# End of layer 3: an added partition maximum in step 28, a preloaded Silu table, VectorE adding y, and tile 31 turned first

### What is the reference?

```python
for layer l in 0..3:                                  # x is (16, 256, 128), float32
    x = x + tanh(g_xattn[l]) * cross_attention_l(x, context)
    x = x + tanh(g_ffn[l])   * ffn_l(x)

# attention of layer 3: 16 heads of 64, 64 context rows per batch
dots = where(mask, (layernorm(x) @ Wq) @ k.T * scale, -inf)
x    = x + tanh(g) * (softmax(dots) @ v @ Wo + bo)

# ffn of layer 3
def act_fake_quant(x, clip):          # the maximum is over the whole tensor
    scale = sigmoid(clip) * max(abs(x)) / 127
    return clip_to(round(x / scale), -128, 127) * scale
def weight_fake_quant(w):             # the maximum is over each row
    scale = max(abs(w), axis=1) / 127
    return clip_to(round(w / scale), -128, 127) * scale
xq = act_fake_quant(x, clip_x)
h  = act_fake_quant(silu(xq @ q(w_gate).T) * (xq @ q(w_up).T), clip_down)
y  = h @ q(w_down).T                  # 352 inner columns; q is weight_fake_quant
x  = x + tanh(g_ffn[3]) * y
```

### What was edited?

In step 28 of layer 3 GpSimd takes a maximum over the partitions of the constant eps, written where the first real maximum is written later; the counts that wait on gmax_done move up by one. ScalarE loads the table of Silu in step 33. VectorE, not GpSimd, adds y to x. In step 31 TensorE turns the probabilities of tile 31 right behind the place of the scores, ahead of the transposes of the norms, the fillings and the drain's busy work; the function turn moves up unchanged.

```diff
--- before.py
+++ after.py
@@ -814,6 +814,8 @@
                         split_tokens(2, t - 32)
                     if a.l == 3 and 19 <= t < 28:
                         round_weights(t - 19)
+                    if a.l == 3 and t == 28:
+                        pool.partition_all_reduce(gmax[:, 0:1], eps[:, :], P, bass.bass_isa.ReduceOp.max).then_inc(s.gmax_done, 1)
 
                 return step
 
@@ -919,6 +921,7 @@
                 pool.wait_ge(s.amax_done, n + 1)
                 pool.partition_all_reduce(gmax[:, n:n + 1], amax1[:, n:n + 1], P, bass.bass_isa.ReduceOp.max).then_inc(s.gmax_done, 1)
 
+            pool.wait_ge(s.gmax_done, 1)
             over_partitions(0)
 
             for g in range(2, GROUPS):
@@ -926,13 +929,6 @@
                 done(pool, s.x_scaled, g)
                 pool.tensor_scalar(xg, xg, MAGIC + QMAX, MAGIC - QMAX - 1.0, ALU.min, ALU.max).then_inc(s.xq_clamped, 1)
             over_partitions(1)
-
-            def add_y(g, r):
-                n = 4 * group_at(3, g)
-                done(pool, s.y_mul, g)
-                pool.tensor_tensor(x[:, n:n + 4, :], y[:, r, :, :], x[:, n:n + 4, :], ALU.add).then_inc(s.y_done, 1)
-            for g in range(GROUPS):
-                add_y(g, g % 2)
 
 
         @block.scalar
@@ -1088,6 +1084,8 @@
                     filled(a.halves - 1)
                     if routed:
                         route_exponential(a.l, t)
+                    if a.l == 3 and t == TILES + 1:
+                        act.preload_act_table(ACT.Silu)
 
                 return step
 
@@ -1957,7 +1955,7 @@
             dve.wait_ge(s.xT2_evac, 4 * TILES)
             dve.wait_ge(s.amax_x_done, TILES)
             dve.tensor_reduce(amax1[:, 0:1], amax_x[:, :], AX.X, ALU.max).then_inc(s.amax_done, 1)
-            dve.wait_ge(s.gmax_done, 1)
+            dve.wait_ge(s.gmax_done, 2)
             q3(dve.tensor_tensor(sx[:, 0:1], gmax[:, 0:1], sig[:, 0:1], ALU.mult))
             q3(dve.reciprocal(sx[:, 1:2], sx[:, 0:1]))
             q3(dve.tensor_scalar(gscale[:, :], q_max[:, 0:6], sx[:, 0:1], None, ALU.mult))
@@ -1991,7 +1989,7 @@
             maximum(GROUPS - 1)
             dve.wait_ge(s.q3_step, 3 + GROUPS)
             dve.tensor_reduce(amax1[:, 1:2], amax[:, 0:GROUPS], AX.X, ALU.max).then_inc(s.amax_done, 1)
-            dve.wait_ge(s.gmax_done, 2)
+            dve.wait_ge(s.gmax_done, 3)
             q3 = link(dve, s.q3_step, [3 + GROUPS])
             q3(dve.tensor_tensor(sx[:, 2:3], gmax[:, 1:2], sig[:, 1:2], ALU.mult))
             q3(dve.reciprocal(sx[:, 3:4], sx[:, 2:3]))
@@ -2011,9 +2009,13 @@
             def scale_y(g):
                 r = g % 2
                 done(dve, s.down3_done, g)
-                done(dve, s.y_done, g - 2)
                 dve.tensor_tensor(y[:, r, :, :], PT[:, BANK * r:BANK * r + BANK].rearrange("p (t d) -> p t d", d=D),
                                   row_scale[:, :].unsqueeze(1).to_broadcast([P, 4, D]), ALU.mult).then_inc(s.y_mul, 1)
+
+            def add_y(g):
+                n = 4 * group_at(3, g)
+                done(dve, s.y_mul, g)
+                dve.tensor_tensor(x[:, n:n + 4, :], y[:, g % 2, :, :], x[:, n:n + 4, :], ALU.add).then_inc(s.y_done, 1)
 
             scale_h(0)
             for g in range(-2, GROUPS):
@@ -2023,6 +2025,8 @@
                     scale_y(g)
                 if g + 2 < GROUPS:
                     clamp_h(g + 2)
+                if g >= 0:
+                    add_y(g)
 
 
         @block.tensor
@@ -2107,6 +2111,17 @@
                 routed, rt0 = a.l in (1, 2), TILES * (a.l - 1)
 
                 def step(t, r, i, between=None):
+
+                    def turn(k):
+                        if a.small:
+                            pe.wait_ge(s.exp_done, a.tile0 + t + 1)
+                        else:
+                            pe.wait_ge(s.probs_done, a.soft0 + t + 1)
+                        done(pe, s.turned_evac, a.half0 + a.halves * (t - 1) + k)
+                        for c in range(4):
+                            o = BANK * k + P * c
+                            ins = pe.transpose(PT[:, o:o + P], probs[:, r, o:o + P], ident[:, :])
+                        ins.then_inc(s.turned, 1)
 
                     n = t + 2
                     if is_tile(n):
@@ -2135,6 +2150,10 @@
                                          mask_add[:, p, :].unsqueeze(1).to_broadcast([P, 8, KEYS]), start=False)
                         ins.then_inc(s.scores_done, 1)
 
+                    ahead = a.l == 3 and isinstance(t, int) and t == TILES - 1
+                    if ahead:
+                        for k in range(a.halves):
+                            turn(k)
                     if a.small:
                         done(pe, s.xT_evac, a.tile0 + min(t + 2, TILES - 1))
                         done(pe, s.xT2_evac, a.tile0 + max(min(t - 4, TILES - 1), -1))
@@ -2243,17 +2262,6 @@
                     if a.halves == 2 and not a.small:
                         fill(0)
 
-                    def turn(k):
-                        if a.small:
-                            pe.wait_ge(s.exp_done, a.tile0 + t + 1)
-                        else:
-                            pe.wait_ge(s.probs_done, a.soft0 + t + 1)
-                        done(pe, s.turned_evac, a.half0 + a.halves * (t - 1) + k)
-                        for c in range(4):
-                            o = BANK * k + P * c
-                            ins = pe.transpose(PT[:, o:o + P], probs[:, r, o:o + P], ident[:, :])
-                        ins.then_inc(s.turned, 1)
-
                     def output():
                         vb = 2 * i + r // 2
                         pe.wait_ge(s.v_evac, a.fill0 + a.halves * vb + a.halves)
@@ -2280,9 +2288,9 @@
                             keys1()
                         else:
                             keep_busy(WARM_DRAIN, S[0][:, 0:P] if a.l else S[1][:, 0:P])
-                    if is_tile(t):
+                    if is_tile(t) and not ahead:
                         turn(0)
-                    if is_tile(t) and a.halves == 2:
+                    if is_tile(t) and not ahead and a.halves == 2:
                         turn(1)
                     if a.small and is_tile(t + 3):
```

### What did one profiled run look like?

One profiled execution on the slowest core, in us unless ns is written; L12 is line 12 of the kernel. 1 busy time (PEld: TensorE's weight loads), 2 busy tenths in 40 slices (PEclk: granted clock), 3 DMA queues, 4 the chain that ended last, 5 costly groups with the idle time before them and its releaser, 6 DMA issues. The chain is left out here.

```text
span 1176.1 us, 23888 instructions
## 1 busy us (share of the span) xinstructions
PE 1058.7 (90%) x7426; PEld 764.0 (65%) x7426; DVE 902.1 (77%) x2320; ACT 571.4 (49%) x1236; POOL 638.8 (54%) x952
## 2 busy tenths in 40 slices
PE   6999887888998889999999997999999999999643
PEld 4666564555666679767677766779866666665413
DVE  3999966999997668677788876667667777777395
ACT  2555533555554335355555543235345555554564
POOL 2555553433254745288766778735146767776203
PEclk8999997999998899999999999999999999999865
DMA  7997020000000136300000000026200000000002
GB/s 198 386 400 294 1 83 1 1 2 2 4 27 24 35 83 172 114 23 21 20 21 20 26 19 30 28 63 169 67 13 19 19 21 19 18 6 1 1 0 71
DMA packets 71555, 74.16 MB, mean 63 GB/s; under 512 B 9866, under 2 KB 57492, under 8 KB 71316
## 3 DMA queue, kind: packets, MB, share of 16 engines
q1 hardware_dynamic: 65300, 60.13, 16.0%
q0 software_dynamic: 6144, 12.64, 3.7%
HBM read 26.97 MB, written 45.78 MB: 62 GB/s over the span
## 5 line engine op out<-in xcount | busy, mean ns | idle before, releaser
L1302 DVE TENSOR_REDUCE nmax<-S 128x16 f32<-128x1024 f32 (+1 forms) x128 | 139.3, 1088 | 83.9 <-PE S L2031 80.8
L785 POOL TENSOR_TENSOR arena<-arena,zinv 128x1024 f32<-128x1024 f32 (+1 forms) x96 | 154.9, 1613 | 65.0 <-DVE zinv L1394 64.3
L2031 PEld LDWEIGHTS OX<-arena,pT 128*128 128x128 f32 x1280 | 151.0, 192 | 45.4 <-issue 44.8
L2031 PE MATMUL OX<-arena,pT 128*128 128x128 f32 x1280 | 165.7, 281 | 5.6 <-ACT pT L1080 5.6
L2031 PE MATMUL S<-arena,xT 128*128 128x512 f32 (+1 forms) x320 | 160.2, 599 | 1.1 <-ACT arena L1050 0.8
L1080 ACT ACTIVATE pT<-PT 128x512 f32<-128x512 f32 x224 | 123.7, 596 | 59.0 <-PE PT L2254 58.5
L753 POOL TENSOR_TENSOR inverse<-moments,eps 128x2 f32<-128x2 f32 (+1 forms) x111 | 21.7, 195 | 210.4 <-DVE moments L1355 151.8
L1360 DVE TENSOR_TENSOR arena<-S,nmax 128x1024 f32<-128x1024 f32 (+1 forms) x128 | 136.0, 1062 | 0.0
L1009 ACT ACTIVATE arena<-arena 128x1024 f32<-128x1024 f32 (+1 forms) x128 | 120.9, 945 | 19.1 <-DVE arena L1360 18.0
L2254 PE MATMUL PT<-ident,arena 128*128 128x128 f32 x896 | 126.0, 282 | 3.9 <-POOL arena L785 3.3
L2254 PEld LDWEIGHTS PT<-ident,arena 128*128 128x128 f32 x896 | 102.6, 144 | 35.3 <-POOL arena L785 18.4
(11 more groups left out here) (379 smaller groups left out, 2374.2 us busy)
## 6 DMA issues: line engine op xcount, KB each, us to landing
x_sorted<-q_in SPq DMA_DIRECT2D x37, 387.0 KB, 5.0
y_sorted<-q_in SPq DMA_DIRECT2D x37, 384.0 KB, 4.8
arena<-x_sorted SPq DMA_DIRECT2D x62, 129.0 KB, 2.4
y_sorted<-arena SPq DMA_DIRECT2D x62, 128.0 KB, 2.1
x<-in_x SPq DMA_DIRECT2D x4, 512.0 KB, 7.4
out<-x SPq DMA_DIRECT2D x8, 256.0 KB, 2.3
moe_flat<-y_sorted,pos POOLq DMA_INDIRECT x96, 2.6
moe_flat<-in_L_gate_up_T SPq DMA_DIRECT2D x1, 1280.0 KB, 6.8
```

Source lines behind the costliest of these rows:

```text
L785: pool.tensor_tensor(pr, pr, z, ALU.mult).then_inc(s.probs_done, 1)
L1302: dve.tensor_reduce(nmax[:, p, 0:H], S[p][:, 0:W].rearrange("p (h k) -> p h k", h=H), AX.X, ALU.max, negate=True).then_inc(s.max_done, 1)
L2031: return pe.matmul(out, lhsT, rhs, start=start, stop=stop)
```

### How long did it take before?

| | |
|---|---|
| median of 3 runs | 1173.68 us |
| span of the profiled execution | 1176.1 us |
| PE busy | 1058.7 us (90%) |
| DVE busy | 902.1 us (77%) |
| POOL busy | 638.8 us (54%) |
| ACT busy | 571.4 us (49%) |

### What was expected?

The prediction took short dependence chains, not one engine, to bound the end of layer 3. A 6.3 us loss less 1.3 for Silu's table gave 5.0 us slower: 1178.5 us, range 1167 to 1181.

### What happened to the run time?

The kernel needs nearly the same time, 0.36% more.

| | before | after |
|---|---|---|
| median | 1173.52 us (16 runs, 1171.17 to 1176.80) | 1177.63 us (16 runs, 1175.69 to 1182.69) |
| ratio to before, 95% interval | | 1.0036 (1.0025 to 1.0047) |
| span of the profiled execution | 1176.1 us | 1177.2 us |
| VectorE busy | 902.1 us | 903.0 us |
| GpSimd busy | 638.8 us | 628.6 us |

The change costs 4.1 us, or 0.36% (0.25 to 0.47%). But most terms of the sum are wrong.

The account below looks back on a forecast made before the run.

Parts of the forecast that it names:

- the sum: Whole kernel: 6.3 us lost at the first real maximum less 1.3 for Silu's table, 5.0 us slower, 1178.5 us.
- each switch costs GpSimd about 6 us, either way and every time: Around step 28's new maximum: switches block GpSimd from 1080.5 to about 1093.6 us; the real maximum pays again.
- The rival, that only a first switch is dear: Step 28's switch fits GpSimd's gap, 4.6 us before the real maximum go; 1167 us, no chance of its own given.
- The size of the stall, 6.3 us at the first real maximum: End of layer 3: of a wait of 8 us, about 6.3 reach the first real maximum.
- a delay of 8 us for GpSimd's product of tile 30: Behind step 28's maximum: GpSimd's product of tile 30, for which TensorE waits, runs 8 us late.
- 1 us off for turning tile 31 first: Step 31 on TensorE: turning tile 31 first wins back some 1 us of the delay.
- Silu's table, 1.28 us, leaves the chain: Behind the first real maximum: loading Silu's table early takes 1.28 us off the chain, counted as 1.3.
- the tail gains nothing: End of the kernel: GpSimd's last adds go, but busy VectorE gets eight of about 0.69 us; counted 0.

### Why was the prediction right, and where its terms were not?

The change gives GpSimd a needless maximum over the partitions, lets ScalarE load Silu's table early, moves the adds of the last result y from GpSimd to VectorE, and turns the last tile of the attention (31) earlier. The kernel became 4.1 us slower (1177.63 us against 1173.52), where 5.0 had been forecast. The main cause is that maximum, taken of a constant in step 28, between GpSimd's products for tiles 29 and 30: GpSimd stands still ahead of it and behind it, and TensorE waits. Put in alone it made the kernel 10.4 us slower (1186.49 us beside 1176.05); the rest of the change without it wins 7 to 8 us (1167.87 beside 1176.05).

**That each switch costs GpSimd about 6 us, either way and every time: right.** A switch is the time in which GpSimd stands still, with nothing to wait for, between an ordinary operation and a partition maximum. The forecast read this from two waits of before, 6.04 us ahead of a maximum and 6.71 us behind it. In the changed kernel there are four: 5.85 and 7.04 us around the constant's maximum, 6.08 and 7.01 around the first real one. The rival, that only a first switch is dear, is out: the real maximum still started 4.2 us behind VectorE's reduction, which is its input. With the constant's maximum moved behind GpSimd's last ordinary operation, directly ahead of the real one, the two maxima ran 0.47 us apart and the ratio was 0.9996: the switches cost, not the instruction.
**The size of the stall, 6.3 us at the first real maximum: too small.** The forecast took a delay of 8 us for GpSimd's product of tile 30, 1 us off for turning tile 31 first, and let 6.3 us arrive. With the constant alone that product came 8.1 us later, but the delay was not shortened on the way: it grew to 10.4 us. In the changed kernel it was 8.6 us later, and 9.8 us arrived. What was left out is TensorE's clock. With the constant alone the granted clock fell to 0.50 (1.2 GHz) while TensorE waited 9.1 us for the product, and tile 30's transposes and matmuls took 1.97 and 3.52 us where they take 1.09 and 2.02 at 2.4 GHz; in the changed kernel they took 1.97 and 2.72. And tile 31 first wins 0.5 us in the trace, not 1, and nothing that can be measured alone (ratio 1.0009).

**That Silu's table, 1.28 us, leaves the chain: wrong.** The stretch between the two real maxima went from 37.51 to 37.40 us. The same switch that the forecast rested on holds GpSimd's next ordinary operation, the clamp (minimum and maximum) of group 2, until 7 us behind the maximum, and ScalarE's wait for that takes the table's place. With the table loaded early, the adds on VectorE, and that clamp on VectorE too, the stretch fell to 36.62 us.

**That the tail gains nothing: wrong, and the largest error of the sum.** Moving only the adds of y to VectorE gave a ratio of 0.9943, some 7 us. 6.0 of them come from the end of the program: it waits for GpSimd's drain, which is over 8.5 us behind GpSimd's last instruction, whatever that was. With the adds on VectorE and one memset of 0.1 us on GpSimd behind them, the gain was gone again (ratio 1.0004), and the program ended 8.9 us behind the last add and not 2.8. The other 1.7 us lie between the second maximum and the last add: 0.6 because VectorE's last add ends sooner behind the last product than GpSimd's did, and 1.1 because VectorE's other operations are faster; one on 1,024 elements took 1.76 us beside GpSimd's adds and 0.75 us without them. The Trainium skill (GPSIMD Engine Reference, 1. Specifications) says that GpSimd shares its SBUF interfaces with VectorE and contends with operations in a 2-port mode or with two inputs in SBUF; the trace agrees by these 1.76 against 0.75 us, though it doesn't show the mode of that operation.

So the sum of 5.0 was near the measured 4.1 because an under-counted loss (6.3 for 9.8) met an uncounted gain (0 for 7.7), with 1.3 for 0.1 at the table. That the constant costs more than it can win was read rightly; the size of the total is luck, and so in part is its direction, for with these gains the loss as it was forecast would have left the kernel 1.5 us faster. One thing stays open. The terms of the traces, read from GpSimd's product of tile 29 on, add up to 2.0 us (97.82 against 95.85), and the two ratios of the constant alone and of the rest alone to 1.0025, or 2.9 us; the medians differ by 4.1 (by the interval 2.9 to 5.5). Some 2 us of the result are in none of these stretches, and single traces can't find them, since that product itself starts up to 9 us earlier or later from one trace to another.

### What carries over to other kernels?

Look at each engine's last instruction and at what follows it: here the program could not end before 8.5 us behind GpSimd's last instruction, and moving GpSimd's last few operations to VectorE, busy as it was, won 6 us at the end. A partition maximum among GpSimd's ordinary operations costs two switches of 6 to 7 us, which an earlier dummy call did not make cheaper; what helps is to end GpSimd's ordinary work early, so that the switch runs behind other engines' work (with the last two roots moved to ScalarE and VectorE, the maximum started 0.15 us behind its input and not 4.1). When a wait is taken away, look again at what else now lies on the chain: with Silu's table load behind the evacuation of the weights, ahead of which nothing waited any more, the way from the product of tile 29 to the second maximum took 59.87 us, and 58.37 once this load and the one for the square root stood earlier.

### What was not expected of the hardware?

- GpSimd's drain at the end lasted until 8.5 us behind its last instruction in all 14 traces (8.46 to 8.54): with 5.5 us of adds ahead of it (9.8 us by the record, which begins earlier), with a partition maximum (9.0), and with a memset of 0.1 us (8.6). The drains of TensorE, ScalarE and VectorE took 0.7 to 1.6 us.
- The switch from a partition maximum back to ordinary operations took 6.7 to 7.3 us where nothing else held it up, about 1 us more than the way there (5.6 to 6.2).
- GpSimd starts the switch as soon as it has done its last ordinary instruction, ahead of the wait for the maximum's input: with the last two roots elsewhere, its configuration stood 0.2 us behind that instruction, and 0.15 us lay between that input and the maximum.
- In executions of the same kernel TensorE's clock fell or did not fall in the drain of the attention; this was 1.61 of the 1.64 us between 24.89 and 26.53 us for the stretch from the product of tile 29 to the first maximum.
